# Window attention: operand tiles per head pair, placed by SyncE, with the maxima as contraction rows

### What is the reference?

```python
# x: (32, 128, 128, 64); layer 0: a 3x3 convolution on quantised, normalised x, added to x
x = x + _L0_conv_ref(_gn(x), W, b)
# layer 1, on _gn(x): channels 0..31 local mixer, channels 32..63 global mixer (FFT), then a projection
def _local_mixer(x1, w_qkv, b_qkv, pos_emb):          # windows of 8x8 = 64 tokens, 4 heads of 8 channels
    qkv = jnp.einsum('bnc,dc->bnd', xw, w_qkv) + b_qkv
    q, k, v = heads(q), heads(k), heads(v)
    q = q * hc ** (-0.5)
    sim = jnp.einsum('bhic,bhjc->bhij', q, k) + pos_emb
    attn = jax.nn.softmax(sim, axis=-1)
    return jnp.einsum('bhij,bhjc->bhic', attn, v)
def _global_mixer(x2, amp_w, amp_b, pha_w, pha_b):
    fre = jnp.fft.rfft2(xc); amp, pha = jnp.abs(fre), jnp.angle(fre)
    ...
    return jnp.abs(jnp.fft.irfft2(out))
x = x + einsum(concat([x1, x2]), proj_w) + proj_b
```

### What does the change do?

The operand tiles `qm` and `ks` now exist per head pair: 32 channel rows (two windows of 16), 64 position rows, and two rows in which the negated maxima stand against ones, 98 in all. The maxima are placed there by two SyncE transfers per unit, the queries by four, and the transposed values by four. The window's pixels are first copied by ScalarE to a contiguous tile `win`; the values are projected with tokens as output rows, so that they need no transpose. The keys are copied out of PSUM with a 0/1 column as the scale, one window's half by ScalarE and the other by VectorE. The first scores of a unit move to the unit before, and the projections of the first two units of the next image move into the output loop.

```diff
+        "c_keys": np.concatenate([np.tile(np.eye(TOK), (1, 4)), np.tile(np.kron(np.eye(2), np.ones((1, TOK))), (1, 2))]),
+        "c_side": (row[:, None] // HC % 2 == np.arange(2)[None, :]) * 1.0,
...
-        qm = sb("qm", [128, 2, PAIRS, HEADS * TOK])
-        ks = sb("ks", [128, 2, PAIRS, 2 * TOK])
-        vt = sb("vt", [128, 2, 2, PAIRS, 2, PVW], bf16)
-        mt = sb("mt", [128, 2, 128], bf16)
+        qm = sb("qm", [128, 2, PAIRS, 2, 128])
+        ks = sb("ks", [128, 2, PAIRS, 2, 128])
+        vt = sb("vt", [128, 2, 2, PAIRS, 2, VW], bf16)
+        mt = sb("mt", [4 * PAIRS, 128])
...
# SyncE
+            def place_q(u, img):
+                r = u % 2
+                eng.wait_ge(act_q.sem, act_q.now(img, u + 1))
+                if u >= 2:
+                    eng.sem_inc(sp_gate, 1)
+                    eng.wait_ge(pe_st.sem, pe_st.now(img, 2 * u - 2))
+                for hp in range(2):
+                    for h in range(2):
+                        row = 64 + (2 * hp + h) * 16
+                        eng.dma_start(qm[h * 16:(h + 1) * 16, r, :, hp, h * TOK:(h + 1) * TOK],
+                                      qs[row:row + 16, :, :]).then_inc(q_in[r].sem, 16)
+            def place_m(u, img):
+                eng.wait_ge(act_mt.sem, act_mt.now(img, u + 1))
+                for s in range(2):
+                    eng.dma_start(qm[CHAN + s:CHAN + s + 1, u % 2, :, :, :].rearrange("p n a x -> p (n a) x"),
+                                  mt[16 * s:16 * s + 16, :]).then_inc(m_in[u % 2].sem, 16)
+            def place_v(u, img):
+                r = u % 2
+                eng.wait_ge(dve_v.sem, dve_v.now(img, u + 1))
+                if u >= 2:
+                    eng.sem_inc(sp_gate, 1)
+                    eng.wait_ge(pe_pv.sem, pe_pv.now(img, 2 * u - 2))
+                for b in range(2):
+                    for s in range(2):
+                        eng.dma_start(vt[s * 64:(s + 1) * 64, r, :, :, s, 1:1 + CA]
+                                      .rearrange("p a (t b) c -> p a t b c", b=2)[:, :, :, b, :],
+                                      vh[b * 64:(b + 1) * 64, r, :, :]
+                                      .rearrange("p a (t s c) -> p a t s c", t=4, s=2)[:, :, :, s, :])\
+                           .then_inc(v_in[r].sem, 16)
+                    for u in range(UNITS):
+                        if u + 1 < UNITS:
+                            place_m(u + 1, i)
+                        if u + 2 < UNITS:
+                            place_q(u + 2, i)
+                        if layer0:
+                            for j in INPUT_AT[u]:
+                                if j + 2 < 8:
+                                    pixels(j + 2, n)
+                        if u >= 1 and u + 1 < UNITS and u != MIDDLE + 1:
+                            place_v(u + 1, i)
...
# TensorE
-                    nc.tensor.matmul(p[:, 0:512], w_qk[:, :], cols, start=True, stop=True)
-                    nc.tensor.matmul(p[:, 512:1024], w_v[:, :], cols, start=True, stop=True).then_inc(pe_qkv.sem, 1)
+                    nc.tensor.matmul(p[:, 0:512], w_qk[:, :], win, start=True, stop=True)
+                    for t in range(4):
+                        last = nc.tensor.matmul(p[:, 512 + 64 * t:512 + 64 * (t + 1)], win[:, 128 * t:128 * t + 128],
+                                                w_v[:, :], start=True, stop=True)
...
-                def values(u, img, nxt):
-                    ...
-                            last = nc.tensor.transpose(p[:, (4 * part + t) * 128:(4 * part + t + 1) * 128],
-                                                       vs[:, part, t * 128:(t + 1) * 128], ident_b)
...
                     for a in range(4):
-                        o = p[:, a * 256:(a + 1) * 256]
-                        nc.tensor.matmul(o, ks[:, u % 2, 4 * s + a, :], qm[:, u % 2, 4 * s + a, :],
-                                         start=True, stop=False)
                         for hp in range(2):
-                            m = 2 * (2 * (4 * s + a) + hp)
-                            last = nc.tensor.matmul(o[:, hp * 128:(hp + 1) * 128], pick[:, m * TOK:(m + 2) * TOK],
-                                                    mt[:, u % 2, :], start=False, stop=hp == 1)
+                            last = nc.tensor.matmul(p[:, (2 * a + hp) * 128:(2 * a + hp + 1) * 128],
+                                                    ks[0:KROWS, u % 2, 4 * s + a, hp, :],
+                                                    qm[0:KROWS, u % 2, 4 * s + a, hp, :], start=True, stop=True)
...
                         weights(u, 0)
+                        if u + 1 < UNITS:
+                            scores(u + 1, i, 0)
                         if u not in (0, MIDDLE + 1):
                             weigh(u - 1, 1)
-                        if layer0:
-                            input0(INPUT_AT[u])
                         if u + 2 < UNITS:
                             project(u + 2, i, 0)
-                        if u + 2 < UNITS:
+                        if u + 1 < UNITS:
                             maxima(u + 1, i, 0)
                         weights(u, 1)
...
                         weigh(u, 0)
-                        if u + 2 < UNITS:
-                            scores(u + 2, i, 0)
...
-                        if u + 2 < UNITS:
-                            values(u + 2, i, 0)
...
# ScalarE
+                def window(u, img):
+                    if u >= 1:
+                        eng.wait_ge(pe_qkv.sem, pe_qkv.now(img, u))
+                    cols = g2[:, WIN * (u // 2):WIN * (u // 2 + 1), 64 * (u % 2):64 * (u % 2) + 64]
+                    act(win.rearrange("p (n w k) -> p w n k", n=PAIRS, w=WIN),
+                        cols.rearrange("p w (n k) -> p w n k", n=PAIRS), ACT.Copy).then_inc(act_win.sem, 1)
...
+                    act(qs[64:128].rearrange("p n t -> p (n t)"), slots.get("qkv", u, nxt)[64:128, 0:512],
+                        ACT.Identity, bias=b_qk[64:128, :]).then_inc(act_q.sem, 1)
...
+                    for hp in range(2):
+                        rows = slice(32 * hp, 32 * hp + 32)
+                        last = act(ks[0:32, u % 2, :, hp, 0:TOK],
+                                   slots.get("qkv", u, nxt)[rows, 0:512].rearrange("p (n t) -> p n t", n=PAIRS),
+                                   ACT.Identity, bias=b_k[rows, 0:1], scale=side[rows, 0:1])
...
-                        for b in range(2):
-                            for s in range(2):
-                                last = act(o[s * 64:(s + 1) * 64, :, b, :, s * 16:(s + 1) * 16],
-                                           p[b * 64:(b + 1) * 64, part, :, s, :].rearrange("p t (k c) -> p t k c", k=2),
-                                           ACT.Copy)
+                    act(vh[:, u % 2, 0, :], slots.get("qkv", u, nxt)[:, 512:768], ACT.Copy).then_inc(act_v.sem, 1)
...
# VectorE
-                    for h in range(HEADS):
-                        last = v.tensor_scalar(qm[0:64, u % 2, :, h * TOK:(h + 1) * TOK], q, head[:, h:h + 1], None,
-                                               ALU.mult)
-                    last.then_inc(dve_qm.sem, 1)
+                    for hp in range(2):
+                        rows = slice(32 * hp, 32 * hp + 32)
+                        last = v.tensor_scalar(ks[0:32, u % 2, :, hp, TOK:2 * TOK],
+                                               slots.get("qkv", u, nxt)[rows, 0:512]
+                                               .rearrange("p (n t) -> p n t", n=PAIRS),
+                                               side[rows, 1:2], b_k[rows, 1:2], ALU.mult, ALU.add)
+                    last.then_inc(dve_k.sem, 1)
```

More of the change, by code:

```diff
@@ L39 @@
 EPS = 1e-5
[L41 to L44, removed]
+INPUT_AT = [range(2 * u, 2 * u + 2) if u < 4 else range(0) for u in range(UNITS)]
+STAT_AT = {4: 0, 5: 1}
+ABS_AT = [{6: range(0, 2), 7: range(2, 5), 8: range(5, 8)}.get(u, range(0)) for u in range(UNITS)]
 CONV_AT = [range(u - 7, u - 6) if 9 <= u < 15 else range(0) for u in range(UNITS)]
-SMALL = ("pv", "ot", "mt", "vt", "stat")
+SMALL = ("pv", "ot", "mt", "stat")
 MIDDLE = UNITS // 2
 PI_BELOW = 3.1415925
-CLEARS = 9
-LOADS = 85
+CLEARS = 8
+LOADS = 93
+CHAN, KROWS = 96, 98
+VW = 2 + CA
+PVS = PVW + 1
 f32, bf16, i32 = mybir.dt.float32, mybir.dt.bfloat16, mybir.dt.int32
@@ L193, in build @@
         group = sb("group", [128, 128])
-        pick = sb("pick", [128, 4 * PAIRS * TOK], bf16)
-        head = sb("head", [2 * CA, HEADS])
         conv_w = sb("conv_w", [128, 9, 128], bf16)
         w_qk = sb("w_qk", [128, 128])
-        w_v = sb("w_v", [128, 128])
+        w_v = sb("w_v", [128, 2 * CA])
         w_p = sb("w_p", [128, 128])
-        b_conv, b_q, b_k, b_v, b_p = (sb(n, [128, 1]) for n in ("b_conv", "b_q", "b_k", "b_v", "b_p"))
+        b_conv, b_qk, b_v, b_p = (sb(n, [128, 1]) for n in ("b_conv", "b_qk", "b_v", "b_p"))
+        side, b_k = sb("side", [128, 2]), sb("b_k", [64, 2])
         half_pi = sb("half_pi", [128, 1])
```

(121 more changed lines are left out.)

219 lines of the change are left out of this document (94 added, 125 removed).

### What did one profiled run look like?

The page is one execution under the profiler, slowest core; times in us unless marked ns, Lnnn a source line. Parts: engine busy times, 40 slices in busy tenths (PEclk is TensorE's granted clock), DMA queues, the critical chain, the costliest instruction groups (busy, mean ns, idle before and its releaser), DMA issues.

```text
span 12127.2 us, 234845 instructions
## 1 busy us (share of the span) xinstructions
PE 10076.8 (83%) x93442; PEld 7659.3 (63%) x93442; DVE 8382.0 (69%) x12233; ACT 7232.8 (60%) x12225; POOL 3142.1 (26%) x1549
## 2 busy tenths in 40 slices
PE   5888888888888888888888888888888888888887
PEld 4666666666666666666666666666666666666666
DVE  5677676676766767767667677676776766767666
ACT  4556665566655666555665556665566655666555
POOL 1222222232222322222222222232222222322223
PEclk9999999999999999999999999999999999999999
DMA  1100111001110011100111100111001110011100
GB/s 37 29 15 15 29 29 29 18 13 29 29 29 21 9 29 29 29 25 5 29 29 29 29 8 22 29 29 29 15 15 29 29 29 16 15 29 29 29 15 15
DMA packets 614470, 287.81 MB, mean 24 GB/s; under 512 B 544656, under 2 KB 547728, under 8 KB 613264
## 3 DMA queue, kind: packets, MB, share of 16 engines
q1 hardware_dynamic: 539536, 136.91, 5.6%
q10 hardware_dynamic: 73728, 134.25, 2.9%
HBM read 136.87 MB, written 134.22 MB: 22 GB/s over the span
## 4 chain that ended last, share of the span: by engine, by line
issue 34%; PE 30%; DVE 16%; ACT 10%; POOL 8%; ACTq 1%; SPq 0%; DVEq 0%; DMA 0%; POOLq 0%
PE large L692 7%; POOL pr L1395 5%; DVE qm L1242 5%; PE large L768 4%; ACT vt L912 3%; PE large L532 3%; DVE bn L1123 2%; PE large L630 2%; PE large L683 2%; PE large L696 2%; ACT pr L967 1%; PE large L553 1%; DVE g L1283 1%; DVE mx L1224 1%; PE large L543 1%
## 5 line engine op out<-in xcount | busy, mean ns | idle before, releaser
L1395 POOL TENSOR_TENSOR pr<-pr 128x1024 bf16<-128x1024 f32 x1024 | 2019.9, 1973 | 6724.1 <-ACT pr L967 6711.3
L692 PE MATMUL large<-qm,ks 128*128 128x256 f32 x8192 | 2733.8, 435 | 87.1 <-issue 87.1
L1242 DVE TENSOR_SCALAR qm<-qs,head 64x512 f32<-64x512 f32 x2048 | 1477.2, 779 | 998.2 <-PE large L696 736.7
L967 ACT ACTIVATE pr<-large 128x1024 f32<-128x1024 f32 x1024 | 1050.4, 1026 | 1503.2 <-PE large L696 1489.7
L692 PEld LDWEIGHTS large<-qm,ks 128*128 128x128 f32 x8192 | 1361.3, 209 | 140.0 <-issue 118.1
L1224 DVE TENSOR_REDUCE mx<-large 128x16 f32<-128x1024 f32 x1024 | 1206.5, 1220 | 311.7 <-PE large L630 297.8
L630 PE MATMUL large<-ks,qm 128*128 128x128 bf16 x8192 | 680.4, 241 | 886.6 <-issue 454.8
L912 ACT ACTIVATE vt<-small 64x128 bf16<-64x128 bf16 x4096 | 1117.1, 273 | 292.1 <-PE small L664 202.7
L696 PEld LDWEIGHTS large<-mt,pick 128*128 128x128 bf16 x8192 | 843.6, 103 | 682.0 <-issue 114.5
L696 PE MATMUL large<-mt,pick 128*128 128x128 bf16 x8192 | 1176.7, 227 | 0.0
L630 PEld LDWEIGHTS large<-ks,qm 128*128 128x128 bf16 x8192 | 571.3, 108 | 941.0 <-issue 845.0
(11 more groups left out here) (137 smaller groups left out, 18938.9 us busy)
## 6 DMA issues: line engine op xcount, KB each, us to landing
gfo<-x SPq DMA_DIRECT2D x512, 256.0 KB, 3.9
out<-planes ACTq DMA_DIRECT2D x512, 256.0 KB, 2.2
qm<-pos_t SPq DMA_DIRECT2D x16, 64.0 KB
ks<-c_eye SPq DMA_DIRECT2D x16, 32.0 KB
xt<-L_conv_W SPq DMA_DIRECT2D x2, 144.0 KB
dft_h<-c_dft_h SPq DMA_DIRECT2D x1, 128.0 KB
inv_h<-c_inv_h SPq DMA_DIRECT2D x1, 128.0 KB
w_p<-proj_t SPq DMA_DIRECT2D x8, 2.0 KB
```

Source lines behind the costliest of these rows:

```text
L692: nc.tensor.matmul(o, ks[:, u % 2, 4 * s + a, :], qm[:, u % 2, 4 * s + a, :], start=True, stop=False)
L967: act(pr[:, s, :, :], slots.get("st", 2 * u + s)[:, :].rearrange("p (a n) -> p a n", a=4), ACT.Exp)\
L1242: last = v.tensor_scalar(qm[0:64, u % 2, :, h * TOK:(h + 1) * TOK], q, head[:, h:h + 1], None, ALU.mult)
L1395: eng.tensor_tensor(w.bitcast(bf16)[:, 0::2], w, w.bitcast(bf16)[:, 1::2], ALU.subtract)\
```

### How fast was the old version?

| | |
|---|---|
| median of 3 runs | 12118.81 us (12113.82 to 12123.54) |
| the profiled execution: span | 12127.2 us |
| TensorE matmul, weight load busy | 10076.8 us (83%), 7659.3 us (63%) |
| VectorE, ScalarE, GpSimd busy | 8382.0 (69%), 7232.8 (60%), 3142.1 us (26%) |
| value transposes, L641, TensorE | 4096, busy 383.1 us |
| value rest, L1233, VectorE | 512, busy 352.3 us |
| key copies, L897, ScalarE | 1024, busy 699.4 us, mean 683 ns |
| first value copy, L889, ScalarE, 128x512 from PSUM | 512, mean 580 ns |
| pixel loads, SyncE's queue, 256 KB each | 512, median 3.9 us from issue to landing |
| packets of SyncE's queue | 539536, 136.91 MB, 5.6% of 16 engines' span |

### What did the forecast say?

The prediction took the kernel to be bound by TensorE, busy 83% of the span. From 12,119 us it took 870 us of TensorE work and 300 us net of waits, giving about 10,950 us, between 10,300 and 11,700.

### Faster or slower?

Slower: a run takes 12.2% more time than it did.

The changed kernel took 13,606.65 us (median of 4 runs, 13,564.54 to 13,615.22) beside 12,120.49 us for the kernel before (12,113.82 to 12,123.54): 1.122 times as long, 95% interval 1.1206 to 1.1238. Its profiled execution has a span of 13,562.4 us and a mean granted TensorE clock of 0.829; the one before had 12,127.2 us and 0.942.

What follows compares the result with a forecast made beforehand.

Steps and rivals of the forecast that it cites:

- 870 us less work on TensorE, on the engine that bounds: TensorE, attention units: cheaper score products and no value transposes, together 1.7 us x 512 = 870 us less.
- 1.3 us had been counted: TensorE's scores, per unit: 16 x 0.22 = 3.5 us instead of 8 x 0.60 = 4.8 us, 1.3 us less.
- the 0.4 us counted for the transposes: TensorE, per unit: the eight value transposes go; 383 us busy overlap their neighbours, so 0.4 us was counted.
- The 800 us of TensorE's waits should mostly go, I count 300 us net: First score product's waits, 455 and 344 us, mostly go; new waits through SyncE and a transfer leave 300 us net gain.
- the masking of the queries: VectorE masks queries four times per attention unit, 779 ns each, 1477 us in all; TensorE's scores were said to wait.
- VectorE loses about 1480 us and gets about 700 us of key copies: VectorE's busy time in the attention units: about 1480 us go, about 700 us of key copies come.
- If the ten transfers came one behind the other: SyncE's queue: ten transfers per unit in a row at 3 us each, kernel about 15,400 us; slower given 0.12.

### Why was the prediction wrong?

The forecast was 10,950 us, between 10,300 and 11,700; the measured time is 13,607 us, 12% above the 12,120 us of before.

**The main cause.** The change also reordered VectorE's work, in lines that the diff above leaves out, and VectorE's program is one fixed sequence. The rest of the values for unit u+2, which has to wait for a projection that TensorE has yet to do, now stood ahead of the element-wise steps of the global mixer, and the second of these steps stood behind the keys and the convolution as well. GpSimd needs those steps, and behind them in its own sequence lies the rest of the attention weights, which TensorE's value product needs. TensorE waited 605 us there, came out of such waits at the lower clock, and made the next projection late. With the two steps alone put back ahead of the value rest and the keys, the changed kernel took 12,497 us instead of 13,607, which is 1,110 of the 1,486 us lost, and TensorE's wait for GpSimd fell to 10 us. The move of the second step alone brought 847 us of that, so its late place weighed more than the value rest's wait ahead of it.

**"870 us less work on TensorE, on the engine that bounds."** This was added up from spacings of the products at the high clock. The work did go: half a unit of scores took 1.87 us at the high clock instead of 2.40, so 1.06 us less per unit where 1.3 us had been counted, and the value transposes are gone. The projection with swapped operands stayed as it was: 1.94 us at the high clock (6337.22 to 6339.16 us) beside 1.91 us before. With the 0.4 us counted for the transposes that is about 1.5 us x 512 = 750 us, an estimate. (The `pick` products that went were two per window pair, not four; the sum does not depend on it, as it went by the spacing of whole pairs.) But TensorE's busy time rose by 276 us, since the sum took the clock as given: a lower clock was a term put at nothing. The mean granted clock fell from 0.942 to 0.829. By estimate, 276 + 750 = about 1,000 us of the busy time are the price of the lower clock. Without an estimate: the same 92,418 TensorE instructions were busy 10,353 us at 0.829, and 9,916 us at 0.872 when only VectorE's order differed. That the clock follows the gaps was shown by a run that added 9,216 products whose results nobody reads ahead of the wait for GpSimd in 8 of 16 units: the clock rose to 0.872 and the time fell by about 250 us. The Trainium skill, "TensorE: Matmul & The Clock Gate", section "HAM oscillation — how this bites in real kernels", describes a kernel in which each tile's wait for a transfer drops the clock so that the next tile starts cold. The trace agrees: the same projection products took 2.05 us where TensorE had just waited 5.98 us for GpSimd, and 1.10 us elsewhere.

**"The 800 us of TensorE's waits should mostly go, I count 300 us net."** This is the step that failed, and it failed in sign. The 800 us were the idle time of the first score products before: 455 us that the trace puts down to nothing and 344 us behind VectorE's value rest. The old waits did go, down to 65 us behind the keys. But TensorE's idle time rose from 2,050 to 3,210 us, 1,160 us more instead of 300 less. The forecast attributed the old waits to the masking of the queries, and rightly: of the 455 us it named "its own sequencer", 393 ended 0.09 to 0.11 us after VectorE's last masking instruction of the unit (in the timeline, for one, masking ended at 6263.92 us and the score products started at 6264.02, after 6.16 us idle). But it asked only what stood there no more. It did not walk through the new sequences of VectorE, ScalarE and TensorE, though the two kernels show them: which job now stands ahead of which, and what each waits for. New waits by that order are 605 us for GpSimd, 612 us of the projection for a slot that the exponential has to empty (the earlier scores take the two slots between), and 475 us of the input transposes for the slot that the copies of the keys have to empty.

**"VectorE loses about 1480 us and gets about 700 us of key copies."** It was 800 us less busy in sum, ScalarE 730 us less. Neither was worth anything in time: both engines idled more.

**"If the ten transfers came one behind the other."** The strongest way to the slower side, 15,400 us from ten transfers in a row at 3 us each, was named at the wrong place. The transfers overlap: SyncE issues one in 0.64 us, and they land in 1.9 to 2.9 us at the median. With all ten per unit left out and the semaphores raised directly, the kernel took 13,643 us, no less. They are not free in every order: with the scores put back to the end of the unit they were waited for 503 us.

What stays open: with VectorE's two steps put back and the scores put back too, the kernel took 12,389 us (1.023 times before, interval 1.0211 to 1.0246), though by the estimate above its TensorE has about 750 us less to do than before. It was busy only 358 us less, at a clock of 0.879, and idled 2,640 us, 590 us more than before. Of that idle time the first scores have 1,072 us (887 before), about 870 of which end with VectorE's copy of the keys, and the input transposes have 534 us (41 before). So the wait that the operand tiles were to remove had not gone in this order: the key copy had taken the place of the masking. No run changed either of the two waits alone, so what each is worth is not shown.

### What carries over to other kernels?

When a change moves jobs within an engine's fixed sequence, write down for each moved job what it waits for and what now stands behind it. Work that a third engine needs should not stand behind a job that waits for another engine, nor behind long jobs that nobody waits for yet. Read freed busy time as worth nothing until it is clear which wait ends last after the change. Where a trace puts a wait down to nothing, look for the instruction on another engine that ends just before the wait does. And where TensorE is the bound, count new gaps twice: once as idle time, and once as the products after them at half the clock.

### What did the runs show of the hardware?

Two things had not been expected. Adding TensorE work to a kernel that TensorE bounds made it faster: 9,216 products more, about 250 us less, the clock from 0.829 to 0.872. And ten placing transfers per unit, 1.4 million packets more (SyncE's queue went from 539,536 to 1,948,832 packets, from 5.6% to 12.8% of 16 engines' span), cost no time that could be measured in the changed order of jobs: without them the kernel took 13,643 us instead of 13,607.
